# Table scatter of a graph kernel: the edge's value multiplied into the narrow one-hot by VectorE instead of ScalarE

### Which function is being tuned?

```python
edge_index = jnp.stack([src, dst])
x = x + _L0_gnn_ref(_layernorm(x), ..., src, dst)
x = x + _L0_ffn_ref(_layernorm(x)[None], ...)[0]
x = x + _L1_gnn_ref(_layernorm(x), edge_index, edge_attr_32, ...)
x = x + _L1_ffn_ref(_layernorm(x)[None], ...)[0]
```

### Which lines change?

The narrow one-hot and its product come from one VectorE instruction, which compares with one scalar per partition and multiplies with another. The buffers `oh_l`, the semaphore `valued` and ScalarE's loop are gone; TensorE waits for `made`.

```diff
-            oh_l = [d.sb(f"oh_l{k}", [P, P], F16) for k in range(RING)]
             oh_p = [d.sb(f"oh_p{k}", [P, P], F16) for k in range(RING)]
@@ VectorE
                                 dve.wait_ge(summed, n + 1)
-                                dve.tensor_scalar(oh_l[k % RING][:, :], c.iota_h[:, 0:P], at_tile(i * BATCH + k, 1), None, ALU.is_equal).then_inc(made, 1)
+                                dve.tensor_scalar(oh_p[k % RING][:, :], c.iota_h[:, 0:P], at_tile(i * BATCH + k, 1), values[:, bass.ds(i * BATCH + k, 1)],
+                                                  ALU.is_equal, ALU.mult).then_inc(made, 1)
                                 dve.tensor_scalar(oh_c[k % RING][:, :], c.iota_h[:, :], at_tile(i * BATCH + k, 0), None, ALU.is_equal).then_inc(made, 1)
@@ ScalarE
-                @block.scalar
-                def _(act):
-                    wins = act.value_load(g.counts[0:1, 2:3], min_val=1, max_val=MAX_WIN)
-                    with act.Fori(0, wins) as w:
-                        with act.Fori(0, ETILES // BATCH) as i:
-                            for k in range(BATCH):
-                                n = w * ETILES + i * BATCH + k
-                                act.wait_ge(made, n * 2 + 2)
-                                act.activation(oh_p[k % RING][:, :], oh_l[k % RING][:, :], ACT.Copy,
-                                               scale=values[:, bass.ds(i * BATCH + k, 1)]).then_inc(valued, 1)
@@ TensorE
-                                pe.wait_ge(valued, n + 1)
+                                pe.wait_ge(made, n * 2 + 2)
                                 pe.matmul(window[:, :], oh_p[k % RING][:, :], oh_c[k % RING][:, :], start=False, stop=True,
                                           skip_group_check=True).then_inc(summed, 1)
```

More of the change, by code:

```diff
@@ L643, in build_neighbour_table @@
                 own_fetched = [d.sem(f"own_fetched{k}") for k in range(2)]
-            seq, made, valued, summed, stored = (d.sem(x) for x in ("seq", "made", "valued", "summed", "stored"))
+            seq, made, summed, stored = (d.sem(x) for x in ("seq", "made", "summed", "stored"))
             at_tile = lambda n, r: place[:, :, :, :, :].rearrange("p u x q r -> p (u x q) r")[:, bass.ds(n, 1), r:r + 1].rearrange("p a r -> p (a r)")
```

### What did one profiled run look like?

The page is one execution under the profiler, slowest core; times in us unless marked ns, Lnnn a source line. Parts: engine busy times, 40 slices in busy tenths (PEclk is TensorE's granted clock), DMA queues, the critical chain, the costliest instruction groups (busy, mean ns, idle before and its releaser), DMA issues. The chain is left out here.

```text
span 4149.5 us, 65523 instructions
## 1 busy us (share of the span) xinstructions
PE 2537.2 (61%) x14664; PEld 1789.2 (43%) x14665; DVE 2304.3 (56%) x6777; ACT 1375.5 (33%) x4120; POOL 1686.5 (41%) x1822
## 2 busy tenths in 40 slices
PE   7668884987344444645999744454455344444489
PEld 4455233821233333434999623333334232232278
DVE  6867996798676777753111234444455444444542
ACT  1035941587567764311444310000001000000044
POOL 0102001030666676530222356566564656665411
PEclk9588975999677767655999866666668667777789
DMA  4066002811776666422222134344332434333300
GB/s 156 20 166 171 12 3 72 212 63 59 205 198 189 193 197 179 133 84 59 77 77 76 53 93 108 104 109 110 104 105 79 107 102 108 108 106 101 81 28 19
DMA packets 258271, 438.47 MB, mean 106 GB/s; under 512 B 101152, under 2 KB 182606, under 8 KB 257942
## 3 DMA queue, kind: packets, MB, share of 16 engines
q0 software_dynamic: 96144, 328.96, 27.7%
q1 hardware_dynamic: 125814, 104.75, 9.2%
q10 hardware_dynamic: 36240, 3.89, 0.7%
HBM read 391.78 MB, written 45.67 MB: 105 GB/s over the span
## 5 line engine op out<-in xcount | busy, mean ns | idle before, releaser
L1184 PE MATMUL gt_part<-gt_wv,all_ident 128*128 128x260 f32 x1776 | 624.6, 513 | 790.1 <-DVE gt_wv L1015 706.8
L935 POOL DMA_INDIRECT gt_rows<-h_rows,gt_idx x888 | 839.3, 945 | 547.0 <-DVE gt_wv L1015 279.0
L1184 PEld LDWEIGHTS gt_part<-gt_wv,all_ident 128*128 128x128 f32 x1776 | 432.8, 256 | 981.9 <-DVE gt_wv L1015 782.0
L935 POOL DMA_INDIRECT att_rows<-kv_rows,att_idx x444 | 466.5, 1051 | 368.7 <-issue 176.6
L1184 PE MATMUL att_part<-att_wv,all_ident 128*128 128x264 f32 x888 | 343.7, 552 | 382.0 <-ACT att_wv L1138 187.9
L1184 PEld LDWEIGHTS att_part<-att_wv,all_ident 128*128 128x128 f32 x888 | 228.1, 271 | 497.2 <-issue 352.9
L1138 ACT ACTIVATE att_wv<-att_rows,att_wv 128x32 f32<-128x32 f32 x1632 | 367.3, 308 | 79.9 <-issue 50.7
L1015 DVE TENSOR_TENSOR gt_wv<-gt_rows,gt_exps 128x1040 f32<-128x1040 f32 (+1 forms) x240 | 280.4, 1169 | 101.7 <-ACT gt_exps L1133 60.9
L1133 ACT ACTIVATE gt_exps<-gt_score 128x20 f32<-128x20 f32 (+1 forms) x240 | 45.5, 190 | 874.3 <-issue 551.1
L1034 DVE TENSOR_TENSOR gt_acc<-gt_acc,gt_part 128x260 f32 x240 | 102.0, 425 | 264.2 <-remote 113.4
L1133 ACT ACT_TABLE_LOAD x63 | 80.8, 1283 | 469.7 <-issue 469.5
(11 more groups left out here) (513 smaller groups left out, 5129.7 us busy)
## 6 DMA issues: line engine op xcount, KB each, us to landing
ex_w<-in_W SPq DMA_DIRECT2D x16, 1024.0 KB, 7.4
ixbs_parts_bc<-key_parts_s SPq DMA_DIRECT2D x14, 1024.0 KB, 5.1
ixbs_parts_bc<-key_parts_s SPq DMA_DIRECT2D x28, 512.0 KB, 6.5
ixbd_parts_bc<-key_parts_d SPq DMA_DIRECT2D x14, 1024.0 KB
ixbd_parts_bc<-key_parts_d SPq DMA_DIRECT2D x28, 512.0 KB
gt_rows<-h_rows,gt_idx POOLq DMA_INDIRECT x888
kv_rows<-qk_kv_all SPq DMA_DIRECT2D x5, 1440.0 KB
att_rows<-kv_rows,att_idx POOLq DMA_INDIRECT x444
```

Of the source, the lines that this page charges most:

```text
L935: pool.indirect_dma_start(out=rows[:, k, r, :], out_offset=None, in_=table, in_offset=bass.IndirectOffsetOnAxis(ap=idx[:, k, r:r + 1], axi ...
L1184: last = pe.matmul(part[:, k, 0:h * av], c.ident[:, :], wv[:, k, first_wv + r, :, :].rearrange("p h f -> p (h f)"), start=(r == 0), stop=( ...
```

### What were the times without the change?

| | |
|---|---|
| median time (three runs) | 4145.94 us |
| profiled execution, time and span | 4151.13 us, 4149.5 us |
| scatter "s", 375.5 to 564.5 us | 189.0 us: VectorE busy 180.1, ScalarE 165.3, TensorE 163.5 |
| scatter "d", 836.5 to 1014.6 us | 178.1 us: VectorE busy 177.9, ScalarE 165.0, TensorE 159.7 |
| narrow one-hot (line 669), wide one-hot (line 670), "s" | mean 247 ns, 343 ns |
| multiply on ScalarE (line 717), "s" and "d" | mean 402 ns, 402 ns |
| matmul (line 732), "s" and "d" | mean 416 ns, 395 ns |

### What was expected?

The prediction took VectorE to set the pace in the two scatter stages. To the kernel before (4146 us) it added 62 us for the second scalar, less 1 us of tails: 4207 us, between 4184 and 4234.

### Did it help?

New time over old: 1.0135, so slower.

The changed kernel takes 4207.06 us (median of 10 runs, 4197.95 to 4221.4); before it was 4146.44 us in the same comparison. The ratio is 1.0135, 95% interval 1.0112 to 1.0157: slower by more than 1%.

What follows compares the result with a forecast made beforehand.

Steps and rivals of the forecast that it cites:

- Who sets the pace: Two scatter stages, 416 edge tiles each: VectorE paces at about 427 ns a tile without a gap; ScalarE's 402 ns keeps up.
- The latency: At each scatter stage's end: taking ScalarE away removes a step of about 0.5 us, 1 us of tails in all.
- The fast column rate stays: Narrow one-hot: losing its fast column rate would add 30 ns a tile or more (25 us); not counted in the forecast.
- The price of the second scalar: Narrow one-hot on VectorE: a second scalar per partition costs 75 ns a tile, 832 x 75 = 62 us.
- The distance in the router: Router's is_equal forms: 206 ns fixed with two scalars, 128 with one, so the second scalar costs about 78 ns.
- The way to the other side: Scatter stages: ring holds VectorE back through ScalarE, second scalar hidden, tile at TensorE's 395 ns; 27 us less, 4119 us.
- The fixed part of an instruction: Scatter stage one-hots: 0.28 ns a column leaves about 124 ns fixed for a VectorE instruction with one scalar.

### Why was the prediction right, and which term was off?

**Main cause: one VectorE instruction a tile reads a second scalar per partition, and VectorE is the engine that sets the pace.** The ScalarE multiply was folded into VectorE's narrow one-hot. With the second scalar alone added to the kernel before (a column of ones, ScalarE kept) the kernel took 4212.16 us, ratio 1.015 (1.0116 to 1.0184); the changed kernel has 1.0135 (1.0112 to 1.0157). Multiplying by a constant instead of by a scalar per partition, in the same instruction, gave 0.9983 (0.9963 to 1.0003).

**Who sets the pace: right.** The forecast read the kernel before so: VectorE starts its two one-hots with no gap, and ScalarE, 402 ns a multiply, keeps up, so taking ScalarE away frees only about 1 us of latency at the stages' ends. In the changed kernel ScalarE does nothing in the stages (0.00 us busy), and they are 55.7 us longer. That VectorE alone set the pace is shown by the run with ScalarE kept: its undisturbed tile went from 425 to 486 ns when only VectorE's narrow instruction was given a second scalar. The latency came back as forecast: from the end of the last wide one-hot to VectorE's copy of the window it was 1.12 us in each stage before, and 0.59 us after. A slower TensorE is not behind the loss either. Its granted clock was 0.95 before and 0.72 after in the disturbed start of stage "d", but in the rest of the stage it was 1.00 before and after (last but two of the columns), and the 425 and 486 ns are from there:

```profile
895.00:1014.60 119.60, 108.31 (x282) 26.82 (x282) 119.60 (x563) 111.93 (x282) 0.00 (x0) 1.00 0.00 0
...
905.00:1069.70 164.70, 132.19 (x340) 32.33 (x339) 164.70 (x678) 0.00 (x0) 0.76 (x1) 1.00 0.01 4
```

**The fast column rate stays: right.** The forecast gave a loss of the rate as an addition that need not come. With the second scalar put on the wide one-hot, 512 columns, the shortest instruction grew by 64 ns (334 to 398); on the narrow one, 128 columns, by 60 (235 to 295). A cost per column would differ fourfold.

**The price of the second scalar: too high.** The forecast took 75 ns a tile, from the distance between instructions in the router (78 ns) and from durations (67 ns). Measured it is 61 ns: 425 to 486 ns a tile where nothing disturbs it, 235 to 296 ns in the shortest instruction. 832 tiles x 61 ns are 51 us, not 62. The 67 ns do not come out of the forecast's own figures: 307 and 245 ns with the columns taken off differ by 64, and 245 ns is in no row (the narrow one-hot's medians are 243 and 259 ns). The router's own two instructions,

```profile
L1350 DVE TENSOR_SCALAR rt_oh_tile<-all_iota_f,rt_sl_f,rt_node_f x50: 305/307/309, 1891.8 to 1925.7; 128x60 f32<-128x60 f32 x50
...
L1349 DVE TENSOR_SCALAR rt_oh_lane<-all_iota_f,rt_sl_f x50: 281/287/290, 1891.6 to 1925.5; 128x128 f32<-128x128 f32 x50
```

at the forecast's 0.56 ns for an f32 column, would have given 58 ns (an estimate from their medians). The distance in the router was a poor ruler; the instruction that ends it waits on a semaphore of TensorE in the program, which may be in that distance; this was not tried.

**What filled the rest was not forecast.** From the first narrow one-hot to the end of the last wide one the two stages grew by 24.0 and 32.7 us, 6 us more than the 51. About 3 us are the loop's turns in stage "s", 125 ns each: they show in the changed kernel and in the one with ScalarE kept whose column of ones moves with the tile, and not where the column is fixed. So they come with the one register instruction more that VectorE's queue needs for the second scalar's moving address. Some 2 us are long delays: distances between narrow starts that are over 100 ns longer than the usual one add up to 11.7 us in "s" and 1.0 us in "d" before, and to 7.1 and 7.7 us after. VectorE's idle time before the narrow one-hot, put down to issue, is 11.6 us after against 6.0 us before, over both stages. What sets these delays is not shown. So the predicted 4207 us met the measured 4207.06 us by a term that was 12 us too large and by smaller ones that it left out: the turns, the delays, 2 us outside the stages, and 3 us by which the medians differ more (60.6 us) than the two profiled executions (57.4 us). The mechanism was right; that the two times agree to 0.1 us is luck.

**The way to the other side: closed.** It supposed that the ring of eight buffers held VectorE back through ScalarE, so that the second scalar would be hidden and the tile would run at TensorE's 395 ns. Nothing was hidden: a second scalar cost its full 61 ns a tile with ScalarE in place and without it.

**The fixed part of an instruction.** Narrow to wide is 162 ns before and 223 ns after. The wide one-hot, 384 columns more, holds VectorE 263 ns, so a column costs 0.26 ns (0.28 in the forecast, from rounded starts); with 128 columns taken off, about 128 and 189 ns are left. The Trainium skill, page "Vector Engine (DVE) Microarchitecture Reference", section "Measured stream behaviour on trn2", puts about 75 ns on an instruction beside its columns, after queue overlap. That figure is from 32-bit streams of 1024 columns and more; the rows here are for short f16 instructions with one and two scalars per partition and lie 53 and 114 ns above it, so here the measurement decides.

### What carries over to other kernels?

Before folding an engine's work into another, see which engine has no gaps: moving a step from an engine that keeps up onto the one that sets the pace costs its full price there, however small, and gives back only a tail (here 61 ns a tile against 1 us in all). Count the scalars per partition of a short VectorE instruction, not its operations: here a second operation with a constant was free, and a second scalar cost about 60 ns, as much as some 230 columns at the 0.26 ns a column of this stage. To price an instruction, take the distance between starts where nothing waits, or the shortest duration: a distance between instructions with a semaphore wait in the program gave 78 ns here for what measured 61.

### What did the runs show of the hardware?

- A second scalar per partition has a price of its own on VectorE, the same for 128 and for 512 f16 columns: 60 and 64 ns in the shortest instruction. It shows in the distance between starts (61 ns for the narrow and 60 ns for the wide instruction), so it is not hidden under the instruction before.
- The one register instruction more that a moving address needs on VectorE's queue (median 40 ns) made no difference that the times can tell: 1.0157 (1.0129 to 1.0185) with it, 1.015 (1.0116 to 1.0184) without. In the traces it is hidden in stage "d" (486 ns a tile with it and without), and in stage "s" each turn of the 16-tile loop takes some 125 ns longer with it. Why the stages differ is not shown.
- VectorE's long delays, up to 2.3 us from one narrow start to the next in the changed kernel, all fall within the first 80 tiles of a stage, some 46 us, while GpSimd's row gathers run. In stage "d" they add up to 1.0 us before and to 6.0 to 12.8 us in every kernel with a second scalar. The gathers ran in stage "d" before as well, and there it was they that took longer, 1.40 us at the median and not 0.95:

```profile
L691 POOL DMA_INDIRECT ixcd_x_ordered<-in_x,ixcd_row_i x25: 946/1395/1861, 835.7 to 885.5; - x25
...
L691 POOL DMA_INDIRECT ixcd_x_ordered<-in_x,ixcd_row_i x25: 942/949/1582, 858.0 to 899.9; - x25
```

The first row is of the kernel before, the second of the changed one. That the two engines hold each other up is not shown, and why VectorE was spared before stays open.
